# A graph kernel's flag pass with its hits and column sums in fp32 instead of 16 bits

## What was changed

`pick` in the flag pass writes its hits as fp32 into the buffers that the rank pass uses too, and `column_sums` multiplies them by an fp32 column of ones. Before, the hits were 16-bit, and so was the column. The two helpers stay as they are.

```diff
-        hit16 = [arena16(17024 + b * GC, GC) for b in range(2)]
...
                         dve.wait_ge(s_bc[h], n * 16 + 16)
-                        pick(h, hit16, s_dhit[h])
+                        pick(h, hit, s_dhit[h])
                         if not fresh:
                             dve.wait_ge(s_hist[h], n + 2 * BODIES)
                         one_hots_high(h, t0, s_oh[h])
...
                         settled(pe)
-                        column_sums(h, hit16, cj[:, J_EARLIER:J_EARLIER + 1], s_sum[h])
+                        column_sums(h, hit, cf[:, K_ONE:K_ONE + 1], s_sum[h])
                         if not (last and u + h == 2):
                             flag_look_up(*next_group(i, u, h), fresh and h == 0)
```

## What the kernel has to compute

```python
def segment_sum(src, seg, n): return jax.ops.segment_sum(src, seg, n)

def _L0(x, edge_index, edge_weight):
    row, col = edge_index
    norm = edge_weight / (segment_sum(edge_weight, row, N)[row] + 1e-10)
    def step(h, _):
        return 0.9 * segment_sum(norm[:, None] * h[col], row, N) + 0.1 * x, None
    return jax.lax.scan(step, x, None, length=10)[0]

x = _layernorm(x + _L0(x, edge_index, edge_weight))
x = _layernorm(x + _L1(x, src, dst, edge_weight, ...))   # weighted sum, then a matmul
x = _layernorm(x + _L2(x, edge_index, ...))              # by 1/sqrt(deg), matmul, relu
x = _layernorm(x + _L3(x, edge_index, edge_attr, ...))   # gated messages, an inner layer norm
```

## Where the time went without the edit

| | before |
|---|---|
| time, median of 3 runs | 3082.86 us (3081.05 to 3087.47) |
| profiled execution | 3060.29 us, span 3058.7 us |
| busy, of the span | PE 65%, DVE 65%, POOL 59%, ACT 27% |
| 115 to 298 us (about the flag pass) | of 183.00 us: PE 165.66, DVE 173.02, ACT 148.30, POOL 163.44 |
| 410 to 560 us (inside the rank pass) | of 150.00 us: PE 150.00, DVE 144.25, ACT 57.43, POOL 115.82 |
| pick (L1344), 16-bit output, flag pass | 28 times, mean 1131 ns |
| pick (L1344), fp32 output, rank pass | 28 times, mean 1142 ns |
| one GpSimd scatter (L771) | 196 times, mean 1056 ns; 0.30 us apart |

### Its profile

The page is one execution under the profiler, slowest core; times in us unless marked ns, Lnnn a source line. Parts: engine busy times, 40 slices in busy tenths (PEclk is TensorE's granted clock), DMA queues, the critical chain, the costliest instruction groups (busy, mean ns, idle before and its releaser), DMA issues.

```text
span 3058.7 us, 46753 instructions
## 1 busy us (share of the span) xinstructions
PE 1984.5 (65%) x14060; PEld 1643.8 (54%) x14060; DVE 1987.4 (65%) x4534; ACT 820.0 (27%) x1652; POOL 1808.2 (59%) x1744
## 2 busy tenths in 40 slices
PE   7897799941998743435878778777687674332211
PEld 6665577731777643334667667666576563322211
DVE  7898999920555577775776766777877775322303
ACT  7786333300111122222222222222222221101000
POOL 7798767877767740003473563653734627677774
PEclk9999899975999855555555555555555555555555
DMA  2342343425323244443444434435344432312100
GB/s 65 65 87 62 77 98 92 103 66 176 95 76 84 60 116 133 112 147 128 153 128 129 146 117 147 140 113 158 91 129 144 121 104 68 106 38 58 23 25 9
DMA packets 257235, 305.25 MB, mean 100 GB/s; under 512 B 152868, under 2 KB 192052, under 8 KB 256950
## 3 DMA queue, kind: packets, MB, share of 16 engines
q1 hardware_dynamic: 160358, 174.67, 20.0%
q10 hardware_dynamic: 44304, 77.63, 8.1%
q0 software_dynamic: 52416, 51.15, 8.0%
HBM read 181.03 MB, written 126.39 MB: 101 GB/s over the span
## 4 chain that ended last, share of the span: by engine, by line
DVE 26%; PE 21%; POOL 15%; issue 15%; ACT 6%; DMA 2%; DVEq 1%; POOLq 1%; SPq 0%; ACTq 0%
POOL out L771 5%; POOL d_sorted L771 5%; PE ps L2283 5%; PE ps L2250 2%; POOL mid L767 2%; POOL shared L767 2%; PE ps L2230 2%; PE ps L2169 2%; DVE lns L1639 2%; PE ps L2203 2%; PE ps L2271 2%; PE ps L2199 1%; PE ps L2174 1%; DVE lns L1633 1%; DVE cm L1743 1%
## 5 line engine op out<-in xcount | busy, mean ns | idle before, releaser
L767 POOL DMA_INDIRECT shared<-d_table,pidx x280 | 297.1, 1061 | 710.0 <-issue 413.7
L767 POOL DMA_INDIRECT shared<-in_node_table,idx x392 | 506.7, 1293 | 132.3 <-issue 120.3
L2283 PE MATMUL ps<-shared,same_s 128*128 128x48 f32 (+1 forms) x1792 | 408.3, 414 | 165.2 <-ACT same_s L1180 165.2
L2283 PEld LDWEIGHTS ps<-shared,same_s 128*128 128x128 f32 x1792 | 395.6, 331 | 179.9 <-issue 176.2
L767 POOL DMA_INDIRECT mid<-d_table,pidx x280 | 325.2, 1161 | 85.3 <-issue 85.3
L2273 PE MATMUL ps<-same,shared 128*48 (+3 forms) x1792 | 156.0, 220 | 265.0 <-DVE shared L1686 265.0
L2273 PEld LDWEIGHTS ps<-same,shared 128*48 128x48 f32 (+1 forms) x1792 | 150.7, 196 | 288.8 <-issue 288.5
L2044 PE MATMUL ps<-same 128*128 128x128 f16 x4116 | 251.2, 223 | 33.5 <-DVE same L1492 17.8
L2044 PEld LDWEIGHTS ps<-same 128*128 128x128 f16 x4116 | 241.2, 100 | 45.3 <-issue 45.2
L771 POOL DMA_INDIRECT d_sorted<-shared,idx x196 | 207.0, 1056 | 66.0 <-issue 52.1
L1333 DVE TENSOR_SCALAR same<-xt,early 128x896 f16<-128x896 f16 x588 | 230.4, 459 | 16.6 <-PE ps L2044 16.4
(11 more groups left out here) (317 smaller groups left out, 3828.1 us busy)
## 6 DMA issues: line engine op xcount, KB each, us to landing
same<-d_hilo SPq DMA_DIRECT2D x112, 224.0 KB, 3.7
d_table<-late SPq DMA_DIRECT2D x60, 343.0 KB, 2.3
late<-in_x_dense ACTq DMA_DIRECT2D x28, 672.0 KB, 4.3
xt<-in_x_turned ACTq DMA_DIRECT2D x28, 672.0 KB, 6.7
out<-late ACTq DMA_DIRECT2D x28, 672.0 KB
shared<-d_y SPq DMA_DIRECT2D x46, 336.0 KB
d_z<-late SPq DMA_DIRECT2D x46, 336.0 KB, 3.0
d_pref<-late SPq DMA_DIRECT2D x42, 343.0 KB
```

The lines of the kernel that those rows point to most:

```text
L767: pool.indirect_dma_start(dst, None, table, bass.IndirectOffsetOnAxis(ap=index, axis=0), bounds_check=rows - 1, oob_is_err=False).then_inc ...
L2283: mm(dst, same_s[:, k * P:(k + 1) * P], msg_f[:, u, k * width:(k + 1) * width], start=(k % GR == 0), stop=False)
```

## On the chip

Change in run time: -1.1%.

The time fell from 3081.95 us (median of 4 runs, 3080.74 to 3087.47) to 3047.27 us (median of 4, 3044.45 to 3052.12): a ratio of 0.9886, 95% interval 0.9867 to 0.9904, or 35 us less.

The account below looks back on a forecast made before the run. The chain through GpSimd's gathers and scatters was taken to bound the sort; a flag pass some 25 us longer would be outweighed, with a gain of 14 us under a cap near 22 us: 3069 us, between 3050 and 3100 us.

Parts of the forecast that it names:

- the price on TensorE: Flag pass: fp32 column sums add about 1.3 us a group, making about 7.0 us a group and a pass some 25 us longer.
- where it counts: Sort: the end waits for GpSimd's node gathers, before the first scatter at 415 us, and scatters to 727 us, not the flag pass.
- I take a gain between the two cases: Whole kernel: a gain of 14 us, chosen between 1.6 gathers a group and a starved state that never sets in.
- the second case: GpSimd in the flag pass: the starved state never sets in, so the gathers finish before the ranks are there.
- the cap: Rank index copy after the flag pass: 393 us against 414 us now, so the gain is at most near 22 us.
- One case: GpSimd in the flag pass: a window of about 2 us gives about 1.6 gathers a group, which about gives back the 25 us.
- The bad case: GpSimd still gets one gather a group, the pass's whole stretch lands on the chain: 3105 us; slower was given 0.24.

## Looking back

### Why the prediction was right in its direction and wrong in its size

**The main cause, shown.** In the kernel before, VectorE ran the flag pass without a gap, and from some moment on a node gather on GpSimd took 5.8 us instead of 1.0 to 1.2 us. The gathers hold up the first scatter, and the scatters end the sort. The fp32 sums make TensorE the slower engine (1.67 us for seven sums instead of 0.31), VectorE then waits some 0.7 us in each group, and no gather is held up: the last starts at 299 us, and the first scatter at 395 us instead of 415 us or, in two further profiles of the kernel before, 430 and 436 us. Slowing TensorE with repeated 16-bit sums alone gave 3033.3 us; filling VectorE's pause in the fp32 kernel with three one-hots that nobody reads gave 3107.5 us, with gathers of 6.92 us (the kernel before took 3087.3 us beside these two). So it is the pause that gains, and fp32 only makes it.

**Right: the price on TensorE.** About 1.3 us more a group, a period of about 7.0 us, and a pass some 25 us longer were forecast. The sums grew by 1.36 us, the period became 6.97 us, and the first rank index came 25.6 us later. Only the pause was smaller than forecast: 0.66 us before the pick where some 0.9 us was taken.

**Right: where it counts.** The prediction put the end on GpSimd's gathers and scatters and not on the flag pass, so that 25 us more of the pass need not cost anything as long as the gathers are late. After the change they are not: GpSimd waits 85 us for the ranks, and the sort still ends earlier. But the ranks now set its end, so the longer pass costs there. With the 16-bit kernel and repeated sums, whose first rank index came 16.0 us sooner than after the change, the last scatter came 16.7 us sooner.

**Wrong: "I take a gain between the two cases".** This step and the next one failed: the second case taken whole would have made the gain 22 us instead of 14, and the other 13 us of the measured 35 lie in the cap. One case counted how long VectorE is out of its one-hots, and gave 1.6 gathers a group for a window of 2 us. The length of the window is not what matters: in the 16-bit kernel two stops of VectorE in a group, one of 0.03 to 0.04 us and one of 0.03 to 0.53 us, let every gather through and gave 3034.3 us, against 3087.3 us for the kernel before in the same comparison. The other case, in which the starvation (gathers that are held up, one to a group) never sets in, held in full: in the fp32 kernel five gathers stand in a group. A gain of 14 us, between the two, is what neither case gives.

**Wrong: "the gain is capped near 22 us".** The cap put the copy of the first rank indices at 393 us against 414 us, which is 21 us and not 22, and that copy did come at 393.65 us. In the two profiles compared the cap is nearly what came, 20.6 us at the first scatter, of which 17.7 us were left at the last scatter and 11.0 us at the end. But that cap was read from a lucky execution. The profiled one took 3060 us, 22 us less than the median that the gain was taken from, and in it the first gather of over 5 us started at 157 us. In two more profiles it started at 139 and 127 us, with the last scatter at 737 and 746 us. Against these the kernel after, at 709 us, ends its sort 28 and 37 us sooner, which fits the 35 us between the medians. That the onset also moves in executions without a profile can't be seen directly and is argued from this; the times of such executions of the kernel before range from 3059.4 to 3093.2 us. The bad case, the whole longer pass on the chain, was put at 3105 us, where the median and 25 us make 3108.

**The page beside the rows.** The Trainium skill, page "SBUF — State Buffer", section "SBUF: two separate sides", says that VectorE in certain modes and GpSimd take one port pair as an exclusive lock, and that a DMA issued by GpSimd then seems blocked because its descriptors can't be written. The traces agree in the effect: 5.83 us against 1.00 us for the same gather. The page has the lock held for one instruction; here a gather waits through fourteen one-hots of about 0.37 us (2.61 us for seven) until the pick, and at other times it passes beside the same one-hots in 1.12 us. No run here changed the mode of the one-hots, so that part of the explanation is the page's.

### What to carry to other kernels

When an engine that is off the chain runs without a gap, look at what GpSimd's DMA issues cost in that stretch, and not only at whether its queue is full: the same gather at 1.1 and at 5.8 us is the sign. A slower engine elsewhere, or a short stop of VectorE, may then be worth more than the work it adds. A short pause did as well as a long one: in the traces the last scatter started at 692 us where VectorE paused mostly for some 0.25 us a group, at 696 us with two stops of mostly under 0.3 us, and at 709 us with the fp32 sums and pauses of some 0.7 us. Before a gain is subtracted from a median, set the profiled execution's own time beside it: where they lie 22 us apart, the profile may show a milder form of the trouble.

### What the runs showed of the hardware that was not expected

- The starvation has an onset and then stays. With VectorE gapless from about 121 us on, gathers mostly went through in 1.0 to 1.3 us, until the first of over 5 us started at 127, 139 or 157 us, in three executions of the same kernel; from there on they came about one a group, each ending with the pick, until the pass ended near 280 us.
- When a gather starts makes no difference that shows: one that began 0.2 us after the first one-hot of a run took 1.12 us at 151.68 us, and one that did so at 200.76 us took 5.84 us. What sets it off stays open.
- In the rank pass VectorE was busy for 144.25 of 150.00 us (410 to 560 us, kernel before), and the 88 scatters there took 1.10 us in the median and 2.55 us at most: a nearly full VectorE did not bring the starvation about. It had short idle stretches there, of 0.16 and 0.48 us in the group around 411 us, which fits what the short stops did in the flag pass; that they are the reason is not shown.
